# Window attention: scores as fp32 products on four row strips, and fewer early loads

## The diff under test

The identity is no longer loaded in a tile of constants: POOL fills a tile with ones and cuts it with an affine select. The pooling matrix comes with the first chunk of x, the small head masks with the window indicators, the q/k weights in two halves on two queues. The chooser, its load and the stacking are gone: k and q are projected straight into 32 rows per head (12 of data, 16 of mask, 4 unused), four heads in 128 partitions, copied as fp32, and multiplied in fp32 with four heads on four row strips. All eight heads keep a bank of their own. The coarse product stands after the first head's maxima product, its scaling goes to ScalarE and its head mask to POOL, and the replication stands between the two halves of `weigh`. One early warming product fewer is issued (8, not 9).

```diff
-        XT, POOLED, COARSE, VPROJ = (4, 5), 1, 6, 7
-        KQ, STACK = (2, 3), (4, 5, 2, 3)
-        SCORE_A, SCORE_B, PV = (0, 1, 4, 5, 2, 3, 2, 3), (0, 1, 4, 5, 0, 1, 2, 3), (7, 4)
+        XT, POOLED, COARSE, VPROJ = (0, 1), 2, 6, 7
+        KQ = (4, 5)
+        XO, REP, PV, ZMAP = 1, 0, (1, 2), 3
...
-            sp.dma_start(xs[:, 0, :], x_tok[:, 0, :]).then_inc(x_in[0], 16)
-            sp.dma_start(cst[:, :], consts).then_inc(cst_in, 16)
+            sp.dma_start(xs_all[:, 0, :], x[:, 0:X_FIRST]).then_inc(x_in[0], 16)
+            sp.dma_start(wts[0:WROWS, :], qk[0:WROWS]).then_inc(qk_in, 16)
             sp.wait_ge(x_in[1], 16)
             sp.dma_start(ind_b[:, :], ind).then_inc(ind_in, 16)
-            sp.dma_start(choose_b[:, :], choose).then_inc(choose_in, 16)
+            sp.dma_start(wv[:, :], wv_from).then_inc(v_in, 16)
             sp.dma_start(small_all[:, :], small).then_inc(small_in, 16)
...
+            nc.gpsimd.memset(ones_tile[:, :], 1.0).then_inc(ones_set, 1)
             nc.gpsimd.memset(half_power[:, :], -0.5).then_inc(pow_set, 1)
+            pool.wait_ge(ones_set, 1)
+            nc.gpsimd.affine_select(ident[:, :], ones_tile[:, :], pattern=[[-1, P]], compare_op=ALU.is_equal, fill=0.0, base=0,
+                                    channel_multiplier=1).then_inc(ident_set, 1)
...
-            pool.wait_ge(cst_in, 16)
+            pool.wait_ge(ident_set, 1)
             pool.wait_ge(xn_done, CHUNKS)
-            nc.gpsimd.tensor_scalar(neg_ident[:, :], ident, -1.0, None, ALU.mult).then_inc(neg_ready, 1)
-            pool.wait_ge(choose_in, 16)
-            nc.gpsimd.tensor_copy(chooser[:, :, :].rearrange("p n m -> p (n m)"), choose_b[:, :]).then_inc(chooser_ready, 1)
...
+            pool.wait_ge(xo_scaled, 1)
+            nc.gpsimd.tensor_tensor(xo_diag[:, :, :], xo_own[:, :, :], own_head.unsqueeze(2).to_broadcast([P, HEADS, D]),
+                                    ALU.mult).then_inc(xo_done, 1)
...
-            act.dma_start(xs[:, 1, :], x_tok[:, 1, :]).then_inc(x_in[1], 16)
-            act.dma_start(wts[:, :], qk).then_inc(qk_in, 16)
-            act.dma_start(wv[:, :], wv_from).then_inc(v_in, 16)
+            act.dma_start(xs[:, 1, :], x[:, X_FIRST:X_ALL]).then_inc(x_in[1], 16)
+            act.dma_start(wts[WROWS:C, :], qk[WROWS:C]).then_inc(qk_in, 16)
...
-            def rounded(g):
-                act.wait_ge(kq_psum, g + 1)
-                nc.scalar.activation(kq_part[:, g, :, :], bank(KQ[g])[0:COMPACT, :].rearrange("p (n k) -> p n k", n=2), ACT.Copy).then_inc(kq_hi, 1)
-
-            def stacked(t):
-                act.wait_ge(stack_psum, t + 1)
-                nc.scalar.activation(kq_st[:, t, :, :], bank(STACK[t]).rearrange("p (n k) -> p n k", n=2), ACT.Copy).then_inc(kq_ready, 1)
-
-            def exp_chunks(h, some):
+            def keys(g):
+                act.wait_ge(k_psum, g + 1)
+                nc.scalar.activation(k_rows[:, g, :], bank(KQ[g])[:, 0:TOK], ACT.Copy).then_inc(k_ready, 1)
+
+            def exps(h):
                 act.wait_ge(b_psum, h + 1)
-                scores = bank(SCORE_B[h]).rearrange("p (c q) -> p c q", c=CHUNKS)
-                nc.scalar.activation(probs[:, h, some, :], scores[:, some, :], ACT.Exp, scale=SCALE).then_inc(exp_done, 1)
-
-            def exps(h):
-                exp_chunks(h, slice(0, CHUNKS))
-
-            rounded(0)
-            rounded(1)
+                scores = bank(h).rearrange("p (c q) -> p c q", c=CHUNKS)
+                nc.scalar.activation(probs[:, h, :, :], scores, ACT.Exp, scale=SCALE).then_inc(exp_done, 1)
+
+            def exp_chunk(h, c):
+                act.wait_ge(b_psum, h + 2)
+                nc.scalar.activation(probs[:, h:h + 2, c, :], ps[:, h:h + 2, TOK * c:TOK * c + TOK], ACT.Exp, scale=SCALE).then_inc(exp_done, 1)
+
+            keys(0)
+            keys(1)
             act.wait_ge(top_neg_done, 1)
             nc.scalar.activation(ec[:, :], bank(COARSE)[:, SC_AT:SC_AT + NWIN], ACT.Exp, bias=top_neg[:, 0:1], scale=COARSE_SCALE,
                                  accum_out=ec_sum[:, 0:1]).then_inc(ec_done, 1)
-            stacked(0)
-            stacked(1)
-
-            stacked(2)
-            stacked(3)
+            act.wait_ge(q_psum, 2)
+            nc.scalar.activation(q_rows[:, 1, :], bank(KQ[1])[:, TOK:2 * TOK], ACT.Copy).then_inc(q_ready[1], 1)
+            act.wait_ge(ec_rec_done, 1)
+            act.wait_ge(xo_psum, 1)
+            nc.scalar.activation(xo_own[:, :, :].rearrange("p h d -> p (h d)"), bank(XO)[:, 0:C], ACT.Identity,
+                                 scale=ec_rec[:, 0:1]).then_inc(xo_scaled, 1)
             act.wait_ge(small_in, 16)
             nc.scalar.activation(pw_part[:, :], pw_sb, ACT.Copy, scale=1.0 / C, accum_out=pw_mid[:, C:C + 1]).then_inc(pw_mean_done, 1)
-            for h in range(HEADS - 2):
+            for h in range(GHEADS):
                 exps(h)
-
-            for c in range(CHUNKS):
-                exp_chunks(6, slice(c, c + 1))
-                exp_chunks(7, slice(c, c + 1))
+            for c in range(CHUNKS):
+                for h in range(GHEADS, HEADS, 2):
+                    exp_chunk(h, c)
...
-            def low_parts(g):
-                low = slice(LOW_ROW, COMPACT)
-                dve.wait_ge(kq_hi, g + 1)
-                nc.vector.tensor_tensor(kq_part[low, g, :, :], bank(KQ[g])[low, :].rearrange("p (n k) -> p n k", n=2),
-                                        kq_part[low, g, :, :].bitcast(F32), ALU.subtract).then_inc(kq_low, 1)
-
             nc.vector.tensor_scalar(top_neg[:, :], top[:, 0:1], -COARSE_SCALE, None, ALU.mult).then_inc(top_neg_done, 1)
-            low_parts(0)
-            low_parts(1)
+            dve.wait_ge(q_psum, 1)
+            nc.vector.tensor_copy(q_rows[:, 0, :], bank(KQ[0])[:, TOK:2 * TOK]).then_inc(q_ready[0], 1)
 
             dve.wait_ge(vc_psum, 1)
             nc.vector.tensor_copy(vc[:, :], bank(VPROJ)[0:NWIN, VC_AT:VC_AT + C]).then_inc(vc_done, 1)
+            dve.wait_ge(ecT_psum, 1)
+            nc.vector.tensor_copy(ecT[:, :], bank(COARSE)[0:NWIN, 0:P]).then_inc(ecT_done, 1)
             dve.wait_ge(v_psum, CHUNKS)
             dve.wait_ge(pool_set, 2)
             nc.vector.tensor_copy(v_aug[:, :, :, 0:D], bank(VPROJ)[:, 0:CHUNKS * C].rearrange("p (c h d) -> p c h d", c=CHUNKS, h=HEADS)).then_inc(v_ready, 1)
 
-            dve.wait_ge(ecT_psum, 1)
-            nc.vector.tensor_copy(ecT[:, :], bank(COARSE)[0:NWIN, 0:P]).then_inc(ecT_done, 1)
+            dve.wait_ge(ec_done, 1)
+            nc.vector.reciprocal(ec_rec[:, :], ec_sum[:, :]).then_inc(ec_rec_done, 1)
...
+            for t in range(PAIRS):
                 maxima(2 * t, 2)
 
-            dve.wait_ge(ec_done, 1)
-            nc.vector.reciprocal(ec_rec[:, :], ec_sum[:, :]).then_inc(ec_rec_done, 1)
-            dve.wait_ge(ec_rec_done, 1)
-            dve.wait_ge(xo_psum, 1)
-            nc.vector.scalar_tensor_tensor(out=xo_diag[:, :, :], in0=bank(COARSE)[:, 0:C].rearrange("p (h d) -> p h d", h=HEADS),
-                                           scalar=ec_rec[:, 0:1], in1=own_head.unsqueeze(2).to_broadcast([P, HEADS, D]),
-                                           op0=ALU.mult, op1=ALU.mult).then_inc(xo_done, 1)
-            maxima(HEADS - 2, 2)
...
             def window_rows(g):
-                return nc.tensor.matmul(bank(KQ[g])[0:COMPACT, 0:TOK], win_rows, in_window, start=False, stop=True, skip_group_check=True)
+                nc.tensor.matmul(bank(KQ[g])[:, 0:TOK], win_rows, in_window, start=False, stop=True, skip_group_check=True).then_inc(k_psum, 1)
+
+            def masked(g):
+                pe.wait_ge(k_ready, g + 1)
+                nc.tensor.matmul(bank(KQ[g])[:, TOK:2 * TOK], mask[:, GHEADS * g:GHEADS * g + GHEADS, :].rearrange("p a m -> p (a m)"), in_window,
+                                 start=False, stop=True, skip_group_check=True).then_inc(q_psum, 1)
...
-                    nc.tensor.matmul(bank(KQ[g])[0:COMPACT, TOK * i:TOK * i + TOK], w[:, n, g, 0:COMPACT], tok[:, :],
+                    nc.tensor.matmul(bank(KQ[g])[:, TOK * i:TOK * i + TOK], w[:, n, g, :], tok[:, :],
                                      start=(first and i == 0), stop=False, skip_group_check=True)
-
-            def stack(t):
-                g, i = t // 2, t % 2
-                pe.wait_ge(kq_low, GROUPS if STACK[t] in KQ else g + 1)
-                for n in range(2):
-                    ins = nc.tensor.matmul(bank(STACK[t])[:, TOK * n:TOK * n + TOK], chooser[:, 2 * i + n, :], kq_part[:, g, n, :],
-                                           start=(n == 0), stop=(n == 0), skip_group_check=True)
-                nc.tensor.matmul(bank(STACK[t])[:, TOK:2 * TOK], mask[:, 2 * t:2 * t + 2, :].rearrange("p a m -> p (a m)"), in_window,
-                                 start=False, stop=True, skip_group_check=True).then_inc(stack_psum, 1)
...
+            pe.wait_ge(mask_done, 1)
+            masked(0)
+            masked(1)
```

(209 more changed lines are left out.)

20 lines of the change are left out of this document (8 added, 12 removed).

## The program it belongs to

```python
xc = x.reshape(B, Hc, r, Wc, r, C).mean(axis=(2, 4))          # 16 windows of 4 x 4 tokens
q, k, v = split(xc @ qkv_w.T)                                 # 8 heads of 12
attn = einsum('bhqd,bhkd->bhqk', q, k) * scale
_, indices = top_k(attn, 4)
xo = einsum('bhqk,bhkd->bhqd', softmax(attn), v)
Q, K, V = split(y @ qkv_w.T)                                  # all 256 tokens
Kg, Vg = K and V of the four chosen windows of each window
a2 = softmax(einsum('bhnqd,bhnkd->bhnqk', Qw, Kg) * scale)
yo = einsum('bhnqk,bhnkd->bhnqd', a2, Vg)
z = 0.5 * dwconv3x3(repeat(xo, r), dwx_w, dwx_b) + 0.5 * yo
x = x + pointwise(dwconv3x3(z, dw_w, dw_b))
t = t + ffn(layernorm(t))    # gate: top 2 of 4 experts; h = gelu(t @ w1 + b1); h @ w2 + b2
```

## Baseline

| | us |
|---|---|
| measured time, median of 3 (lowest to highest) | 43.62 (43.23 to 43.77) |
| the profiled execution's own time | 43.88 |
| its span on the slowest core (all cores 40.8 to 42.0) | 42.0 |
| TensorE busy | 38.3 (91%) |
| VectorE busy | 26.3 (63%) |
| ScalarE busy | 19.5 (46%) |
| POOL busy | 17.7 (42%) |

### Profiler output for the unedited kernel

How to read it: one execution, slowest core, us unless ns; L and a number is a source line. 1 busy time by engine, 2 the same in 40 slices (tenths; PEclk the granted TensorE clock), 3 DMA queues, 4 the chain that set the end, 5 groups by cost and what they waited for, 6 DMA issues and landing times.

```text
span 42.0 us, 842 instructions; the slowest of 8 cores (40.8 to 42.0 us)
## 1 busy us (share of the span) xinstructions
PE 38.3 (91%) x282; PEld 28.3 (67%) x283; DVE 26.3 (63%) x100; ACT 19.5 (46%) x49; POOL 17.7 (42%) x37
## 2 busy tenths in 40 slices
PE   2999989999899999999999999999999999999700
PEld 1333244996777777776444989944899999999600
DVE  1897434649939998860317289785630688997510
ACT  0094055267397329893830079305395535533000
POOL 4946359920000599999999300081039200000000
DMA  0291899899991000000000000000000000000011
GB/s 0 67 150 10 237 162 220 196 329 279 265 331 32 0 0 16 0 0 0 0 0 0 8 0 0 0 0 0 0 16 0 0 0 0 0 0 0 0 49 45
DMA packets 1955, 2.53 MB, mean 60 GB/s; under 512 B 848, under 2 KB 1712, under 8 KB 1952
## 3 DMA queue, kind: packets, MB, share of 16 engines
q1 hardware_dynamic: 1584, 2.33, 21.9%
q10 hardware_dynamic: 368, 0.16, 2.7%
HBM read 2.39 MB, written 0.10 MB: 59 GB/s over the span
## 4 chain that ended last, share of the span: by engine, by line
PE 74%; DMA 11%; DVE 7%; issue 2%; SPq 1%
PE ps L853 12%; DMA cst<-in_consts 11%; PE ps L721 6%; PE ps L810 6%; PE ps L631 6%; PE ps L736 5%; PE ps L841 5%; PE ps L727 4%; PE ps L711 4%; PE ps L844 3%; PE ps L842 3%; PE ps L669 3%; PE ps L662 2%; DVE kq_part L458 2%; PE ps L793 2%
## 5 line engine op out<-in xcount | busy, mean ns | idle before, releaser
L631 PE MATMUL ps<-const-bfloat16-1.0 128*128 128x512 bf16 x21 | 8.0, 517 | 0.8 <-PEq L969 0.8
L853 PE MATMUL ps<-w_sb,hid 128*128 128x96 f32 x48 | 6.6, 269 | 0.0
L396 ACT ACTIVATE hid<-ps 128x256 f32<-128x256 f32 x12 | 4.5, 383 | 3.7 <-PE ps L844 3.7
L853 PEld LDWEIGHTS ps<-w_sb,hid 128*128 128x128 f32 x48 | 6.1, 191 | 0.0
L349 ACT ACTIVATE probs<-ps 128x512 f32<-128x512 f32 (+1 forms) x10 | 4.5, 513 | 2.4 <-PE ps L727 2.4
L631 PEld LDWEIGHTS ps<-const-bfloat16-1.0 128*128 128x128 bf16 x22 | 2.8, 132 | 3.6 <-issue 2.7
L477 DVE TENSOR_REDUCE row_max<-ps 128x4 fp32r<-128x1024 f32 x4 | 4.7, 1220 | 0.8 <-PE ps L711 0.8
L841 PE MATMUL ps<-t_hi,w_hi 97*128 97x256 f32 x12 | 4.2, 352 | 0.0
L305 POOL TENSOR_TENSOR w_lo<-w_sb,w_hi 97x384 fp32r<-97x384 f32 x4 | 4.0, 1002 | 0.3
L842 PE MATMUL ps<-t_hi,w_lo 97*128 97x256 f32 x12 | 3.3, 280 | 0.0
L844 PE MATMUL ps<-t_lo,w_hi 97*128 97x256 f32 x12 | 3.2, 280 | 0.0
(11 more groups left out here) (155 smaller groups left out, 80.2 us busy)
## 6 DMA issues: line engine op xcount, KB each, us to landing
w_sb<-in_w SPq DMA_DIRECT2D x1, 672.0 KB, 6.8
w_sb<-in_w SPq DMA_DIRECT2D x1, 576.0 KB, 7.5
upc_sb<-in_upc SPq DMA_DIRECT2D x1, 248.0 KB, 4.5
b_sb<-in_b SPq DMA_DIRECT2D x1, 192.0 KB, 7.5
choose_b<-in_choose SPq DMA_DIRECT2D x1, 112.0 KB, 3.1
small_sb<-in_small SPq DMA_DIRECT2D x1, 103.7 KB, 3.2
out<-acc SPq DMA_DIRECT2D x2, 48.0 KB, 1.5
cst<-in_consts SPq DMA_DIRECT2D x1, 92.0 KB, 4.5
```

The costliest lines, as they stand in the source:

```text
L396: nc.scalar.activation(hid[:, n, :], bank(UP[n % len(UP)])[:, 0:TOK], ACT.Gelu).then_inc(hid_done, 1)
L631: nc.tensor.matmul(bank(k)[:, 0:blocks * P], ones(P), ones(blocks * P), start=True, stop=True)
L853: ins = nc.tensor.matmul(bank(Y[e][c])[:, C * c:C * c + C], hid[:, n, P * c:P * c + P], w2_sb[:, n, :], start=(j == 0 and (c == 0 or Y[e][ ...
```

## Expected

The four maxima were to be the limit: mask 8.9, maxima until 15.9, minus-max products 16.6, scores 17.9, weighing and replication 20.5 against 21.55. Gaining 1.05 of 43.62 us gave 42.6, between 41.8 and 43.9.

## Timing with the edit

Slower: a run takes 2.7% more time than it did.

The changed kernel takes 44.68 us (median of 6 runs, 44.59 to 44.77) against 43.57 us before (43.23 to 43.77): a ratio of 1.027, with a 95% interval of 1.022 to 1.032. It is slower by 1.1 us, where 42.6 was forecast. The ratio and its interval leave out one of the six runs of the changed kernel (44.72 us), which counts as slow; its time lies among the others.

The account below looks back on a forecast made before the run.

Parts of the forecast that it names:

- The start saves 0.8 us: Kernel start: identity made on POOL, pooling matrix with x, q/k weights on two queues; 0.8 us off a 1.0 us wait.
- Scores start 1.5 us sooner after the mask: Mask to first scores: the staging of k and q goes, about 0.8 us stays, so scores start some 1.5 us sooner.
- A group of eight fp32 products on four row strips takes 1.3 us: Score products: 3.4 us one after another, 1.0 if row strips overlap; 1.3 us expected as an estimate.
- strips that don't overlap: Score products: first and last groups would each cost 2 us more, time about 47 us; no chance of its own given.
- The four maxima run back to back and become the limit; after them come 0.66 us of minus-max products: Attention stage: four maxima of 1.22 us run until 15.9 us, then the last minus-max products take 0.66, to 16.6.
- a term for the replication: End of the attention stage: replication taken as 0.65 us between the weighing of the two halves of four heads.
- From the first scores to the end of the weighing: 10.8 us: Attention stage: first group of scores from 9.7 us, last four heads weighed by 20.5, against 21.55 before.
- 2.65 us of weighing and replication on TensorE: After the second scores end at 17.9 us: four heads weighed 1.0, replication 0.65, other four 1.0, to 20.5.
- The clock stays up: Whole kernel: the prediction says nothing of TensorE's clock and gives no size or chance for a fall.
- The base: Whole kernel: weighing ends at 20.5 against 21.55 us, the rest unchanged, so 1.05 us are gained of 43.62.

## Afterwards

### Why the prediction was wrong

**The main cause.** The changed kernel is slower because of where its coarse product stands. TensorE does it behind the minus-max products of head 0 (the products that put the negated row maxima under the second scores), in the bank of head 1, and then waits until ScalarE has scaled it. With that product and its wait alone moved to between the two groups of first scores, in bank 7, the kernel took 43.33 us instead of 44.68. The place costs twice.

- On the chain: 0.40 us of product and 0.48 us until TensorE goes on, where nothing else covers them. From the first scores to the end of the weighing a core at full clock took 11.01 us; with the product moved it took 10.49, so 0.52 us come back (the rest is then spent in waiting for the next maxima).
- In the clock: TensorE had just idled 0.6 us for the first maxima, and idles 0.5 us more, 1.1 of 2 us together. In the six runs 16 of 48 cores had a low mean clock; in the profiled one the granted clock of core 0 fell to 0.50 (1.2 GHz) right behind these waits, for about 3.4 us, and a group of eight second scores took 2.02 us where a core at full clock took 1.07. Such a core ended at 42.5 to 42.7 us, one at full clock at 42.0 at most, and the time is that of the slowest core. With both waits filled (three warming products ahead of the second group of first scores, and the minus-max products of head 0 done twice) no core of 32 fell, and the time was 44.12 us, 0.56 less, though the filling added 0.26 us of its own. By that sum the clock is worth some 0.8 us, an estimate; 1.35 less 0.52 leaves 0.8 as well.

Point by point:

- *The start saves 0.8 us.* Right in direction, mis-sized. The new start alone, on the kernel before, took 43.16 against 43.64 us: 0.48. The wait for the identity is gone, but ten warming products stand ahead of the first real product, and on the slow starters each takes 0.43 us and not 0.22. On core 5 that product stands in the chain at 5.26 us, though its input was ready at 4.61; before, the latest core had it at 5.73. So the end of the warming became the limit, which the forecast left out.
- *Scores start 1.5 us sooner after the mask.* Right in direction, 0.35 us too high: 2.36 us between mask and first scores became 1.21 (8.26 to 9.47 on core 0), 1.15 less.
- *A group of eight fp32 products on four row strips takes 1.3 us.* The mechanism was right, and it went a little better: 1.07 to 1.20 us, where one after another would be 3.4. The danger that the forecast took for the strongest, strips that don't overlap, did not come. The Trainium skill, page "TensorEngine Tiling (Array Packing)", section "Theoretical Speedup", gives up to 4x for a contraction of 32 rows or less; this trace shows 3.4 / 1.07 = 3.2, within it.
- *The four maxima run back to back and become the limit; after them come 0.66 us of minus-max products.* The maxima ran so, 4.62 us for four. But on core 4, which kept its clock, they were done at 16.15 us and TensorE finished the second scores of the first four heads only at 16.29, so that all minus-max products of the other four heads, 1.16 us, stood behind. The 0.88 us of the coarse product and the wait for its scaling had pushed the second scores back. The sum had a term for the replication and none for the coarse product, which it put at nothing: this is the step that failed. With the product moved, the last minus-max products ended 0.77 us behind the maxima (16.10 to 16.87), near the 0.66 of the forecast; in the changed kernel it was 1.30 (16.15 to 17.45).
- *From the first scores to the end of the weighing: 10.8 us* (9.7 to 20.5). At full clock 11.0, near by luck: scores were cheaper than set down, the coarse product dearer, and the end took another path. Behind the second scores the forecast had 2.65 us of weighing and replication on TensorE; what ran there was 2.05 us of ScalarE's exponentials of the last four heads and then 0.64 of weighing.
- *The clock stays up.* Never said, and assumed in each term. The forecast itself had TensorE wait for maxima, after a kernel that kept it busy at eight tenths or more in these slices, and put no price on what follows such idle time. This is the other half of the step that failed. On core 0 the second scores took 2.02 us and not 1.07, and eight minus-max products 1.77 and not 1.16: 1.56 us in all. That core had begun its first scores 0.86 us sooner than core 4 (9.47 against 10.33), so it ended only 0.7 us later (42.5 against 41.8).
- *The base.* The times of the stages came from an execution of 43.88 us and the gain was taken off the median of 43.62. Counted from the execution whose rows it used, the forecast would have been 42.8, still far below 44.68.

What the new scores are worth: the kernel with the new start and old scores took 43.16 us; with the new start, the new scores and the coarse product between the two groups of first scores it took 43.10 (with two warming products beside it) and 43.33 (without them). Dropping the chooser, the low parts and the stacking gained nothing that can be measured. The chains show where it went: with the old scores the stage was 9.46 us, all of it products on TensorE; with the product moved it was 10.49, with 1.23 us of VectorE's maxima and 2.06 of ScalarE's last exponentials on the chain.

What stays open: which cores fall. All eight cores of the profiled execution had the same 1.1 us of idle time, and six kept their clock; the runs had one to four falling cores each. The two that fell, 0 and 1, are those whose first scores began earliest (9.47 and 9.43 us, the others at 9.83 to 10.40) and whose ten first warming products ended earliest. That is one execution, and no run tests it. Nor was the wait of 0.6 us for the first maxima tried alone.

### What to carry to other kernels

Before shortening a stage on TensorE, list the waits that the shorter stage will have, and look whether a short product with a round trip to another engine stands behind one of them: put it where the engine is idle anyway. Where several short waits lie close together, price them twice: once for themselves and once for what may follow at half clock (here 1.1 us of waits, then 1.56 us lost on core 0, and some 0.8 us in the kernel's time), since on eight cores the slowest counts and one such core is enough. A layout that takes all eight banks leaves no bank for a warming product; fill such a gap ahead of the stage, or do a product over again in its own bank. Both kept the clock up here, and with both the kernel took 44.12 us; moving the product so that its wait fell into the gap was worth 0.8 us more (43.33), with nothing filled.

### What was not expected of the hardware

- Two waits of 0.6 and 0.5 us, 1.1 us idle in a stretch of 2, were followed by a granted clock of 0.50 for 3.4 us on core 0, and on a third of all cores of six runs the mean clock was as low as its own. With one wait of 0.5 us alone no core fell (0 of 32 with the first gap filled, 0 of 80 with the product moved).
- Eight fp32 products of 32 rows and 256 columns on four row strips took 1.07 us, 0.13 each. In the kernel before, four fp32r products of 64 rows on two row strips took 0.43, 0.11 each, no less than the 0.12 that 112-row ones took at that width (two in 0.23). Four strips in fp32 paid and two strips in fp32r did not; whether the type or the number of strips makes the difference, no run separates.
- At the start the granted clock reads 1.00 while warming products of 512 columns take 0.43 us instead of 0.22, on core 5 still at 5.7 us. There the length of the products shows the speed, and the column doesn't.
